# A table for the order of TensorE's groups of values among the takes of scores

**Profile.** One profiled execution on the slowest core, in us unless ns is written; L12 is line 12 of the kernel. 1 busy time (PEld: TensorE's weight loads), 2 busy tenths in 40 slices (PEclk: granted clock), 3 DMA queues, 4 the chain that ended last, 5 costly groups with the idle time before them and its releaser, 6 DMA issues.

```text
span 829.8 us, 14688 instructions
## 1 busy us (share of the span) xinstructions
PE 723.5 (87%) x4885; PEld 346.9 (42%) x4891; DVE 515.4 (62%) x720; ACT 562.1 (68%) x777; POOL 199.5 (24%) x198
## 2 busy tenths in 40 slices
PE   3499998496999999999999999999999985899980
PEld 1478887152222222222222222222222243788870
DVE  7754443776756855785686577568557757534443
ACT  1233333332999999999999999999999952233332
POOL 5067776355000000000000000000000001577762
PEclk9599999697999999999999999999999997899995
DMA  9511111334210010011001001100100001111114
GB/s 288 201 36 47 46 48 46 114 101 135 72 50 20 22 39 30 11 40 39 19 20 39 30 9 39 39 19 20 39 0 0 1 1 51 34 46 44 49 45 155
DMA packets 23444, 43.23 MB, mean 52 GB/s; under 512 B 4226, under 2 KB 15590, under 8 KB 21936
## 3 DMA queue, kind: packets, MB, share of 16 engines
q1 hardware_dynamic: 17872, 30.90, 11.4%
q0 software_dynamic: 4672, 9.06, 3.8%
q10 hardware_dynamic: 864, 2.82, 0.9%
HBM read 30.89 MB, written 12.32 MB: 52 GB/s over the span
## 4 chain that ended last, share of the span: by engine, by line
PE 59%; issue 12%; DVE 8%; POOL 8%; DMA 5%; ACT 5%; SPq 0%; ACTq 0%; DVEq 0%; POOLq 0%
PE PS L1180 27%; PE PS L1153 21%; POOL xg L709 5%; ACT shared L1221 5%; POOL y_dram L714 3%; PE PS L592 3%; PE PS L836 2%; DMA xg<-xn_dram,idx 2%; PE PS L601 2%; DVE XN L422 1%; DMA shared<-y_dram 1%; DVE X L767 1%; PE PS L542 1%; PE PS L455 1%; PE PS L443 1%
## 5 line engine op out<-in xcount | busy, mean ns | idle before, releaser
L1221 ACT ACTIVATE shared<-PS 128x1024 f32<-128x1024 f32 x480 | 446.2, 1133 | 18.8 <-PE PS L1153 16.5
L1180 PE MATMUL PS<-shared,vslot 128*32 128x512 f32 x1920 | 256.6, 606 | 2.5 <-DVE sg L1276 1.6
L1153 PE MATMUL PS<-qslot,kslot 64*128 64x512 f32 x1024 | 220.7, 481 | 9.2 <-ACT shared L1221 7.7
L1153 PEld LDWEIGHTS PS<-qslot,kslot 64*128 64x128 f32 x1024 | 91.3, 184 | 260.9 <-ACT shared L1221 230.6
L429 POOL TENSOR_SCALAR XN<-X,mv,rstd 128x128 f32<-128x128 f32 x9 | 7.5, 843 | 502.6 <-DVE rstd L418 502.6
L592 PE MATMUL PS<-xgT,wcur 128*128 128x128 f32 x864 | 112.8, 280 | 5.2 <-DVE wcur L687 2.9
L1267 DVE SCALAR_TENSOR_TENSOR XNT<-XNT,cosT 128x2048 f32<-128x2048 f32 x48 | 110.0, 2292 | 1.6
L592 PEld LDWEIGHTS PS<-xgT,wcur 128*128 128x128 f32 x864 | 101.9, 191 | 13.6 <-issue 8.9
L680 DVE TENSOR_TENSOR hidT<-PS,sg 128x384 f32<-128x384 f32 x72 | 40.2, 558 | 101.2 <-PE PS L592 101.2
L709 POOL DMA_INDIRECT xg<-xn_dram,idx x74 | 73.5, 993 | 62.6 <-DVE idx L512 40.6
L1276 DVE STREAM_TRANSPOSE sg<-PS 128x512 f32<-128x512 f32 x16 | 11.5, 717 | 119.2 <-PE PS L1180 119.2
(11 more groups left out here) (157 smaller groups left out, 509.0 us busy)
## 6 DMA issues: line engine op xcount, KB each, us to landing
kslot<-k_dram SPq DMA_DIRECT2D x30, 256.0 KB
shared<-y_dram SPq DMA_DIRECT2D x16, 256.0 KB, 5.1
qslot<-q_dram SPq DMA_DIRECT2D x31, 128.0 KB
xn_dram<-XN SPq DMA_DIRECT2D x2, 1024.0 KB, 3.9
k_dram<-shared SPq DMA_DIRECT2D x4, 512.0 KB, 3.1
q_dram<-shared SPq DMA_DIRECT2D x8, 256.0 KB, 2.8
Wgu<-in_L_ffn_Wg SPq DMA_DIRECT2D x1, 1584.0 KB, 9.7
Wgu<-in_L_ffn_Wu SPq DMA_DIRECT2D x1, 1584.0 KB, 14.0
```

Of the source, the lines that this page charges most:

```text
L1153: last = nc.tensor.matmul(PS[:, TAKE * (t % BUFS) + j, :], kslot[rows, r, kt * P:(kt + 1) * P].bitcast(F32R), qslot[rows, r, c_ // RG * CH ...
L1180: last = nc.tensor.matmul(PS[32 * c_:32 * c_ + 32, V_BANK[r], :], weights, powers, start=(at == 0), stop=(at == NT - 1))
L1221: nc.scalar.activation(EXP[:, u:u + TAKE, :], PS[:, b:b + TAKE, :], ACT.Exp, scale=LN2).then_inc(exped, 1)
```

**Old kernel.**

| | us |
|---|---|
| median of 3 runs (835.03 to 836.74) | 835.18 |
| profiled execution, its own time | 831.57 |
| span of the profiled execution | 829.8 |
| PE busy in the span | 723.5 (87%) |
| ACT busy | 562.1 (68%) |
| DVE busy | 515.4 (62%) |
| in 350 to 450 us: PE, ACT, DVE busy | 98.12, 95.44, 66.21 |

**Reference program.**

```python
x = x + 0.5 * _L0_ffn_ref(_layernorm(x), ...)      # 9 experts, top 2
x = x + _L0_attn_ref(_layernorm(x), ...)
x = x + 0.5 * _L0_ffn_ref(_layernorm(x), ...)

# in _L0_attn_ref, h = 16, s = 2048, hd = 8
attn = jnp.einsum('bhqd,bhkd->bhqk', query, key) / scale
attn = jax.nn.softmax(attn, axis=-1)
out = jnp.einsum('bhqk,bhkd->bhqd', attn, value)
```

**Change tried.** A table `ORDER` names each group with the take behind whose step it is issued, in place of the rule. Groups 0 and 1 move from takes 1 and 3 to 2 and 5, the mixed group from 6 to 8, groups 6, 13 and 14 from 13, 27 and 29 to 14, 28 and 30, and VectorE's group from 31 to 26, between groups 12 and 13. The other groups keep their takes. The accumulation's first group is still group 0; its last is now group 15.

```diff
--- before.py
+++ after.py
@@ -86,8 +86,12 @@
 KA = 2
 DVE_TAKES = (2 * KA, 2 * KA + 3)
 ACT_TAKES = [t for t in range(HEAD_TAKES) if t not in DVE_TAKES]
-REST = "rest of the two tiles"
-GROUPS = [0, 1, REST] + list(range(KA + 2, NT)) + ["VectorE"]
+REST, OWN = "rest of the two tiles", "VectorE's"
+
+
+ORDER = [(0, 2), (1, 5), (REST, 8), (4, 9), (5, 11), (6, 14), (7, 15), (8, 17), (9, 19), (10, 21), (11, 23), (12, 25),
+         (OWN, 26), (13, 28), (14, 30), (15, 31)]
+GROUPS = [g for g, _ in ORDER]
 
 LOG2E = float(np.float32(1.0 / np.log(2.0)))
 LN2 = float(np.log(2.0))
@@ -1116,18 +1120,13 @@
 
             if g == REST:
                 return [(KA + 1, 0), (KA + 1, 1), (KA, 2), (KA, 3)]
-            if g == "VectorE":
+            if g == OWN:
                 return [(KA, 0), (KA, 1), (KA + 1, 2), (KA + 1, 3)]
             return [(g, c_) for c_ in range(NC)]
 
-        def last_take(g):
-
-            takes = [(kt * NC + c_) // TAKE for kt, c_ in group_units(g)]
-            return HEAD_TAKES - 1 if g == "VectorE" else max(takes)
-
         def group_of_take(th):
             for at, g in enumerate(GROUPS):
-                if g != "VectorE" and th in [(kt * NC + c_) // TAKE for kt, c_ in group_units(g)]:
+                if g != OWN and th in [(kt * NC + c_) // TAKE for kt, c_ in group_units(g)]:
                     return at
 
         def attention_tensor(pe):
@@ -1168,11 +1167,11 @@
 
                     if not (fixed and n == 0 and r < 2):
                         pe.wait_ge(o_copied, n * SLOTS + (0, 0, 1)[r])
-                if GROUPS[at] == "VectorE":
+                if GROUPS[at] == OWN:
                     pe.wait_ge(pow_done, n * SLOTS + (r + 1))
                 for kt, c_ in group_units(GROUPS[at]):
                     t, j = divmod(kt * NC + c_, TAKE)
-                    if GROUPS[at] == "VectorE":
+                    if GROUPS[at] == OWN:
                         weights, powers = vslot[:, r, NT + kt - KA, :], EV[:, c_ * CH:(c_ + 1) * CH]
                     else:
                         u = (r * len(ACT_TAKES) + ACT_TAKES.index(t)) % RING_TAKES * TAKE + j
@@ -1189,7 +1188,7 @@
                         scores(n, t + BUFS)
                     else:
                         taken(n, t)
-                    while v < heads * NT and v // NT * HEAD_TAKES + last_take(GROUPS[v % NT]) == t:
+                    while v < heads * NT and v // NT * HEAD_TAKES + ORDER[v % NT][1] == t:
                         values(n, v)
                         v += 1
```

**Outcome.** The kernel now needs 2.3% less time.

The changed kernel takes 815.38 us (median of 4 runs, 814.96 to 817.82) against 835.11 us (833.25 to 836.74) for the kernel before: a ratio of 0.9772, 95% interval 0.9751 to 0.9792, 19.7 us less. The profiled executions differ less, 813.3 against 829.8 us of span, 16.5: the one of before (831.57 us) was faster than all four runs in its median, so some 3 of the 19.7 us are not to be found in these two traces.

What follows compares the result with a forecast made beforehand. The prediction took ScalarE to bound attention, paused by TensorE's late scores around the change of heads. Net 0.8 us a head, of 0.92 idle, times 16 heads gave 13 us less: 822 us, range 814 to 832.

Steps and rivals of the forecast that it cites:

- What bounds the stage: Inside attention: ScalarE bounds the stage at 28.93 us a head, and TensorE makes it pause around the change of heads.
- The cause of the longer stop: At the change of heads: the order of TensorE's work, with VectorE's group behind a head's last group, delays the scores.
- the stop of 0.71 us: ScalarE's longer pause, at the change of heads, until 444.54; the prediction found it gone after the change.
- one price: VectorE's group and the next head's first two groups, moved together: net 0.8 us a head, not priced apart.
- the 0.97 us: VectorE's group on TensorE, 441.29 to 442.26, behind a head's last group; the new table takes it out there.
- the two waits of 0.1 to 0.2 us: Takes 6 to 9, where groups still stand close: two waits of about 0.1 to 0.2 us may stay.
- The 0.92 us of idle time: ScalarE's idle time in one head before the change, 0.71 and 0.21 us, of which 0.8 net was to go.
- The restarts: ScalarE's exponentials after a pause: one restart less saves some of the exponential's start-up; no separate size given.
- VectorE's powers: Needed by the moved group at take 26: last step ends at 434.89, leaving about 1.4 us of slack.
- The way to slower: VectorE's chain 2.5 us later, TensorE stands about 1.1 us a head at the moved group: 853 us; slower 0.07.

**Why the time fell, and where the prediction was right and wrong.**

**The main cause.** The early groups of values (the next head's groups 0 and 1 and the mixed one) were too close to VectorE's takes 4 and 7. TensorE makes scores for these two takes as for any other, but they give ScalarE nothing to do. Before, just two takes of scores stood between a head's last group and group 0, one of them VectorE's: 1.66 us of TensorE's work (442.26 to 443.92 us in its timeline: two takes and a group) for one exponential of 0.93 us. With the three early groups alone moved to takes 2, 5 and 8 the kernel took 819.2 us against 834.25, 15.1 us less; with VectorE's group alone moved to take 26 it took 831.18, 3.1 us less; the whole change gave 19.7 us (835.11 to 815.38). After the change three takes of scores stand before group 0 and three before group 1, and ScalarE, idle for 1.18 us a head before (3.53 in three heads), is idle for 0.15.

**What bounds the stage: right.** The prediction had ScalarE as the bound, stopped by TensorE's late scores around the change of heads. Of the 3.62 us by which three heads got shorter, 3.08 were such idle time. The sign followed from that, and a time within 814 to 832; 815.38 lies near the range's fast end.

**The cause of the longer stop: half right.** The prediction read the stop of 0.71 us as VectorE's group, 0.97 us behind a head's last group, followed by two takes and group 0; it put VectorE's group first and gave both moves one price. The step that failed is that the 0.97 us leaves ScalarE's way when that group moves. With that group alone moved, the stop at take 5 fell to 0.37 us (0.71 in every third head) and the one at take 3 went, but a new one of 0.28 us came behind the moved group, and the kernel gained 3.1 us. With the early groups alone moved, the 0.97 us stayed where it was, no more than 0.13 us of pause was left behind it, and the kernel gained 15.1 us. So a burst of TensorE's work ahead of a wait is not the wait's whole cause: ScalarE has up to three takes ahead, and by these runs what uses them up is the sum of TensorE's work per exponential over the whole stretch from the last group to take 9.

**The size: too small.** The forecast was 0.8 us a head, 13 us; measured were 29.06 - 27.86 = 1.21 us a head in the loop, 19.7 us between the medians and 16.5 between the two traces, in which the first head got longer by 0.8 us. One term was nearly right and three were off:
- Of the two waits of 0.1 to 0.2 us that the prediction kept in takes 6 to 9, one is there: after the change ScalarE is idle for 0.45 us in three heads, 0.15 a head, at take 6.
- Every third head stopped for 1.14 us, not 0.71. The two stops that the prediction read were of the other kind. In the third, group 0 also waited 0.36 us for VectorE to empty the bank of sums that it shares with the head before; with group 0 later, that wait is gone. That is 0.43 / 3 = 0.14 us a head.
- The 0.92 us of idle time left out the pause of 0.12 us at take 3, which the rows of the timeline do not part at.
- The restarts were named but hardly counted. With fewer pauses the busy time fell by 0.54 us in three heads, 0.18 a head.

With these, 0.92 + 0.14 + 0.12 - 0.15 + 0.18 = 1.21 us, as measured.

**VectorE's powers: right.** The moved group needs them, and their slack was estimated at 1.4 us and is 1.54: the last power step ends at 427.98, the group starts at 429.52. The way to slower, a wait for the powers, did not come up.

**Do the parts add up?** The early groups alone gave 15.1 us and VectorE's group alone 3.1, nearly the whole 19.7. But the table is one thing: with groups 6, 13 and 14 at their later takes and VectorE's group still at take 31, three groups (14, 15 and VectorE's) crowd behind takes 30 and 31, ScalarE stops 0.64 us a head, and the kernel takes 825.76 us, 6.6 more than with the early groups alone. And of the early groups, 0 alone gave 7.2 us (828.41 against 835.62) and the other two alone 1.6 (834.01): moving only group 0 passed the stop on, 0.72 us, to take 8. How much of each part goes to the single entries for 6, 13 and 14 was not tried.

**What is left.** The busy times from 350 to 450 us after the change (columns PE, PEld, DVE, ACT, POOL, then TensorE's clock, DMA share and GB/s):

```profile
350.00:450.00 100.00, 98.72 (x692) 28.28 (x688) 74.08 (x58) 99.41 (x109) 0.00 (x0) 1.00 0.09 32
```

ScalarE is busy 99.41 of 100 us, where it was 95.44 before, so 0.59 us of idle time are left in these 100. The 0.927 us an exponential still holds late scores. A stretch after the change without a pause, its first and its tenth exponential:

```profile
415.56 1.06 ACT L1220 ACTIVATE shared<-PS 128x1024 f32<-128x1024 f32 x1
...
423.69 1.17 ACT L1220 ACTIVATE shared<-PS 128x1024 f32<-128x1024 f32 x1
```

Nine steps of start to start take 8.13 us, 0.903 each, and of end to end (416.62 to 424.86) 8.24 us, 0.916 each. Thirty at either pace are 27.1 or 27.5 us, against 27.86 a head: by this estimate 0.4 to 0.8 us a head are left. No run tried for it, and TensorE, busy 98.72 of the 100 us, may not have the room.

The Trainium skill, "ScalarE: Activation LUTs", section "What ACT_TABLE_LOAD costs", says that back-to-back ACTIVATEs overlap by about 93 ns. The trace shows more, and the measurement decides: the shortest exponential took 1015 ns, as this row on ScalarE's line has it (min/median/max), and in a stretch without a pause they started 903 ns apart, an overlap of at least 0.11 us.

```profile
L1220 ACT ACTIVATE shared<-PS x480: 1015/1099/1268, 207.8 to 654.9; 128x1024 f32<-128x1024 f32 x160
```

**What to carry to other kernels.**

Where one engine feeds a second through a few buffers, count the feeder's work per item that the second one takes, over the whole stretch in which its buffers run down, and not just the piece of work that stands right before the wait. Items that go to a third engine cost the feeder time and cover none, so put its other work away from them. Moving one piece tends to move the wait to the next close piece; place them all, and read every kind of loop turn, since one head in three had a wait that the others didn't show. Take idle time from the busy time of a stretch and not from the rows of a timeline alone, which ran on across pauses of 0.12 and 0.13 us here.

**What had not been expected of the hardware.**

A stop costs ScalarE more than its idle time: the overlap with the exponential before is lost too. In three heads the busy time fell by 0.54 us when the pauses went from three a head (at takes 3, 5 and 10) to one, 0.09 us for each of the six; with the early groups alone moved there were two a head, and three heads had 83.32 us of busy time, between the 83.66 of before and the 83.12 after the change. From the start of a take's scores on an idle buffer to the start of its exponential the rows show 0.62 us (443.92 to 444.54 before), of which the two matmuls of the take, whose ends are modelled, are 0.50, so scores that start when ScalarE goes idle are already late.
